# Two-layer graph network on one core: loads and VectorE work of the node stage reordered, gathers of both table parts in one matmul, TensorE loop over unit pairs, softmax reductions on TensorE

### What is the reference?

```python
h = relu(layernorm(x))
# layer 0
msg = relu(bn(relu(bn(h))[src] @ w1 + b1))
kern = (relu(edge_attr_128 @ kw1 + kb1) @ kw2 + kb2).reshape(-1, 65, 64)
msg = einsum('ejk,ek->ej', kern[:, 1:], msg) + kern[:, 0]
update = relu(bn(segment_sum(msg * edge_weight[:, None], dst, 500)))
x = x + bn(update @ w2 + b2)
# layer 1, 8 heads of 32
h = relu(layernorm(x))
q, k, v = (h @ W + b for W, b in ((Wq, bq), (Wk, bk), (Wv, bv)))
alpha = softmax((q[dst] * (k[src] + edge_attr_64 @ We + be)).sum(-1) / sqrt(32), axis=0)
out = x + segment_sum(v[src] * alpha, dst, 500) + bias      # dst and src are the two rows of one list, swapped here
```

### Which lines change?

In the node stage the sync queue loads the first edge block and two of the three parts of the source rows early, VectorE no longer waits for GpSimd's constants, and the weights of later stages leave this stage: Tbd is loaded in the edge stage and awaited at unit 6, Wq, Wk, Wv and We are loaded in node stage 1. The addition of a constant row to the residual moves from GpSimd to VectorE in node stage 1. In the edge stage one matmul of 128 columns gathers both table parts where two of 64 columns accumulated them; VectorE adds the parts where ScalarE copied their sum. TensorE's program has a loop over three pairs of units and the last five units unrolled, where all eleven were unrolled. In the scores stage the value table is stored in eight pieces during the first eight blocks. In the values stage the two reductions over partitions go to TensorE, and the division by the total is applied when the transposed result is copied from PSUM.

```diff
+            load_edges(sp, a, s, 0, 0)
             sp.wait_ge(win_ready, 1)
...
+            sp.wait_ge(rows_ready, 1)
+            sp.dma_start(src_d.rearrange("(g a) -> g a", a=C4 * P), srf[:, :, :].rearrange("g a e -> g (a e)")).then_inc(src_out, 16)
...
+            srow = src_d.rearrange("(k s e) -> s k e", s=SUBS, e=SUB * P)[0:1, :, :]
+            for j, ks in enumerate(SROW_PARTS[:2]):
+                sp.dma_start(s.srows[:, ks, :], srow[:, ks, :].to_broadcast([NP, ks.stop - ks.start, SUB * P])).then_inc(s.srows_in[j], 16)
+            load_edges(sp, a, s, 1, 1)
+            sp.dma_start(dst_d.rearrange("(g a) -> g a", a=C4 * P), drf[:, :, :].rearrange("g a e -> g (a e)")).then_inc(rows_out, 16)
+            sp.wait_ge(nodes_ready, 1)
...
-            for u in range(2):
-                load_edges(sp, a, s, u, u)
-            sp.wait_ge(rows_out, 48 + 16 * 2 * (VROW // D))
-            srow = src_d.rearrange("(k s e) -> s k e", s=SUBS, e=SUB * P)[0:1, :, :]
...
+            sp.wait_ge(rows_out, 32 + 16 * 2 * (VROW // D))
...
+            act.wait_ge(sqrt_in, 1)
+            act.activation(vr[:, :], vv[:, :], ACT.Sqrt).then_inc(vv_ready, 1)
...
             act.dma_start(mtab.rearrange("(b p) d -> p b d", p=NP), s.Mf[:, :, :]).then_inc(s.m_out, 16)
-            act.dma_start(s.Tbd[:, :, :].rearrange("p i j -> p (i j)"), a["Tbd"]).then_inc(s.t_in, 16)
-            for i, n in enumerate(("Wq", "Wk", "Wv")):
-                act.dma_start(s.W[:, :, i, :], a[n].rearrange("(k p) j -> p k j", p=P)).then_inc(s.w_in, 16)
-            for p in range(2):
-                act.dma_start(s.mv[p][0:DE1, :], a["We"]).then_inc(s.we_in, 16)
...
+            ch.link(nc.gpsimd.memset(s.ident[:, :], 0.0))
+            ch(nc.gpsimd.affine_select(out=s.ident[:, :], in_=s.ident[:, :], compare_op=ALU.not_equal, fill=1.0,
+                                       base=0, pattern=[[-1, P]], channel_multiplier=1))
...
-            pl.wait_ge(h_ready, 1)
-            ch(nc.gpsimd.tensor_tensor(s.xres[:, :, :], s.xres[:, :, :], cout[:, :].unsqueeze(1).to_broadcast([NP, NB, D]), ALU.add))
...
-            ve.wait_ge(pool, 6)
-            ch(nc.vector.tensor_copy(drf[:, :, :], dr[:, :, :]))
...
+            ch.link(nc.vector.tensor_copy(drf[:, :, :], dr[:, :, :]))
             ch(nc.vector.tensor_reduce(lo[:, :], drf[:, :, :], AX, ALU.min))
...
+            nc.vector.tensor_tensor(span[:, :], hi[:, :], lo[:, :], ALU.subtract).then_inc(win_ready, 1)
+            nc.vector.tensor_copy(srf[:, :, :], sr[:, :, :]).then_inc(rows_ready, 1)
...
+            ch.link(nc.vector.tensor_reduce(span1[:, :], spans[:, :], AX, ALU.max))
+            count_rounds(WIN, span1, s.rounds)
...
+            ve.wait_ge(vv_ready, 1)
+            nc.vector.reciprocal(vr[:, :], vr[:, :]).then_inc(vr_ready, 1)
...
         def _(sp):
+            for k in range(2, 4):
+                load_edges(sp, a, s, k, k)
+            ks = SROW_PARTS[2]
+            sp.dma_start(s.srows[:, ks, :], src_d.rearrange("(k s e) -> s k e", s=SUBS, e=SUB * P)[0:1, ks, :].to_broadcast([NP, ks.stop - ks.start, SUB * P]))\
+              .then_inc(s.srows_in[2], 16)
+            sp.dma_start(s.Tbd[:, :, :].rearrange("p i j -> p (i j)"), a["Tbd"]).then_inc(s.t_in, 16)
             with sp.Fori(0, rounds(sp)) as r:
-                for k in range(2, UNITS):
-                    if k >= 4:
-                        sp.wait_ge(hidT_done, r * UNITS + (k - 1))
+                for k in range(4, UNITS):
+                    sp.wait_ge(hidT_done, r * UNITS + (k - 1))
                     load_edges(sp, a, s, k, 2 + k % 2)
...
-                        for part in range(2):
-                            last = nc.tensor.matmul(s.ps[2][:, c * H0:(c + 1) * H0], ohT[k % 2][:, b, c * P:(c + 1) * P], s.Mt[:, b, part * H0:(part + 1) * H0],
-                                                    start=(b == 0 and part == 0), stop=(b == NB - 1 and part == 1))
+                        last = nc.tensor.matmul(s.ps[2][:, c * P:(c + 1) * P], ohT[p][:, b, c * P:(c + 1) * P], s.Mt[:, b, :],
+                                                start=(b == 0), stop=(b == NB - 1))
                 last.then_inc(g_done, 1)
...
-                    last = nc.tensor.matmul(s.ps[3 + q][half, at + KI * WIN:at + YW], hid[k % 2][:, q * 4 + c, :], maskw[:, (k * QUADS + q) * 4 + c, :],
+                    last = nc.tensor.matmul(s.ps[3 + q][half, at + KI * WIN:at + YW], hid[p][:, q * 4 + c, :], X[q][:, c, KH, :],
...
+                def unit(k, t, p, behind=None, more=2):
+                    for q in range(QUADS):
+                        sums(r, k, t, p, q)
+                        if q == 0 and more > 0:
+                            turned(r, k + 1, 1 - p)
+                        if q == 1 and more > 0:
+                            gathered(r, k + 1, 1 - p)
+                        if q == 2 and more > 1:
+                            hidden(r, k + 2, t + 1, p)
+                        if behind:
+                            behind(q)
+                with pe.Fori(0, SEG_END[0] // 2) as t:
+                    for p in range(2):
+                        unit(t * 2 + p, t, p)
+                for k in range(SEG_END[0], UNITS):
...
-                            last = apply_T(v, KJ * slot // slots, KJ * (slot + 1) // slots)
+                    def table(q):
+                        slot = (k - SEG_END[v]) * QUADS + q
+                        if slot == 0:
+                            pe.wait_ge(bt_kept, r * (UNITS * QUADS) + (SEG_END[v] * QUADS + QUADS))
+                            if v == 0:
+                                pe.wait_ge(s.t_in, 16)
+                                pe.wait_ge(ut_kept, r + 1)
+                        apply_T(v, KJ * slot // slots, KJ * (slot + 1) // slots)
+                    unit(k, k // 2, k % 2, table, UNITS - 1 - k)
                 pe.wait_ge(bt_kept, (r + 1) * (UNITS * QUADS) + QUADS)
                 apply_T(SEGS - 1, 0, KJ).then_inc(ut_done, 1)
...
-                keep_gathered(r, 0)
...
-                        if q == 1 and k + 1 < UNITS:
-                            keep_gathered(r, k + 1)
...
+                def add_parts(k):
+                    n = r * UNITS + k
+                    ve.wait_ge(g_done, n + 1)
+                    ve.wait_ge(bt_done, n * QUADS + 1)
+                    parts = s.ps[2][:, :].rearrange("p (c a j) -> p c a j", a=2, j=H0)
+                    nc.vector.tensor_copy(mglo[:, :, :], parts[:, :, 1, :]).then_inc(lo_kept, 1)
+                    ve.wait_ge(lo_kept, n + 1)
+                    nc.vector.tensor_tensor(mg[k % 2][:, 0:4, :], parts[:, :, 0, :], mglo[:, :, :], ALU.add).then_inc(g_kept, 1)
...
+                add_parts(0)
...
+                        if q == 2 and k + 1 < UNITS:
+                            add_parts(k + 1)
                         if k + 1 < UNITS:
                             outer(k + 1, q)
...
+            for i, n in enumerate(("Wq", "Wk", "Wv")):
+                sp.dma_start(s.W[:, :, i, :], a[n].rearrange("(k p) j -> p k j", p=P)).then_inc(s.w_in, 16)
+            for p in range(2):
+                sp.dma_start(s.mv[p][0:DE1, :], a["We"]).then_inc(s.we_in, 16)
...
+            ch.link(nc.vector.tensor_tensor(s.xres[:, :, :], s.xres[:, :, :], s.cout[:, :].unsqueeze(1).to_broadcast([NP, NB, D]), ALU.add))
...
+                    sp.dma_start(vtab[p, ds(t * NP, NP), :], s.vbd[:, p, ds(t, 1), :, :].rearrange("p b h x -> p (b h x)")[:, 0:VROW]).then_inc(s.v_out, 16)
...
-                blocks(sp, loads)
+                sp.wait_ge(s.v_ready, 1)
+                sp.wait_ge(s.v_out, r * VTAB_OUT + 1)
+                sp.sem_inc(waited_sp, 1)
+                with sp.Fori(0, NB) as t:
+                    for p in range(2):
+                        loads_and_table(t * 2 + p, t, p, 2)
+                for k in range(2 * NB, NBK):
+                    loads(k, k // 2, k % 2, min(2, NBK - 1 - k))
                 sp.sem_inc(starts_read, 1)
-                sp.wait_ge(s.v_ready, 1)
-                sp.wait_ge(s.v_out, r * 32 + 1)
-                for f in range(2):
-                    sp.dma_start(vtab[f, 0:N, :].rearrange("(b p) x -> p b x", p=NP),
-                                 s.vbd[:, f, :, :, :].rearrange("p b h x -> p b (h x)")[:, :, 0:VROW]).then_inc(s.v_out, 16)
...
-            pl.wait_ge(pm_ready, 1)
-            nc.gpsimd.partition_all_reduce(am[:, :], pm[:, :], P, bass.bass_isa.ReduceOp.max).then_inc(am_ready, 1)
...
-            pl.wait_ge(sm_ready, 1)
-            nc.gpsimd.partition_all_reduce(pm[:, :], sm[:, :], P, bass.bass_isa.ReduceOp.add).then_inc(total_ready, 1)
...
+            act.wait_ge(rsum_ready, 1)
             act.wait_ge(all_done, 1)
-            act.activation(outT[:, 0, :], s.ps[6][:, 0:N], ACT.Copy).then_inc(outT_kept, 1)
+            act.activation(outT[:, 0, :], s.ps[6][:, 0:N], ACT.Copy, scale=rsum[:, 0:1]).then_inc(outT_kept, 1)
...
+            pe.wait_ge(pm_ready, 1)
```

(67 more changed lines are left out.)

139 lines of the change are left out of this document (75 added, 64 removed).

### What did one profiled run look like?

The page is one execution under the profiler, slowest core; times in us unless marked ns, Lnnn a source line. Parts: engine busy times, 40 slices in busy tenths (PEclk is TensorE's granted clock), DMA queues, the critical chain, the costliest instruction groups (busy, mean ns, idle before and its releaser), DMA issues. The chain is left out here.

```text
span 529.6 us, 8481 instructions
## 1 busy us (share of the span) xinstructions
PE 396.8 (75%) x2373; PEld 296.6 (56%) x2373; DVE 317.0 (60%) x573; ACT 84.5 (16%) x150; POOL 232.4 (44%) x252
## 2 busy tenths in 40 slices
PE   0400699999999995273998899896015999999993
PEld 0100577878888994162997788785003555555551
DVE  1952324545223301254499999996567888888862
ACT  1100023232222110000010101010010222222220
POOL 1341767777777000302367777776102333333310
PEclk9999988888888689568799999998656999999997
DMA  4278553434311100104456666665300000000001
GB/s 119 62 215 193 165 142 101 128 94 137 84 27 24 5 1 0 49 6 137 140 150 183 183 185 179 186 191 183 95 21 0 26 27 25 26 26 25 25 20 39
DMA packets 30401, 47.96 MB, mean 91 GB/s; under 512 B 7698, under 2 KB 17636, under 8 KB 30249
## 3 DMA queue, kind: packets, MB, share of 16 engines
q1 hardware_dynamic: 20399, 29.14, 18.0%
q0 software_dynamic: 7040, 14.43, 10.8%
q10 hardware_dynamic: 2938, 4.08, 3.1%
HBM read 43.64 MB, written 3.98 MB: 90 GB/s over the span
## 5 line engine op out<-in xcount | busy, mean ns | idle before, releaser
L965 POOL DMA_INDIRECT qg<-qtab,idx x88 | 85.8, 975 | 65.3 <-ACT idx L978 29.0
L544 POOL DMA_INDIRECT mg<-mtab,src_i x88 | 91.2, 1037 | 34.9 <-issue 30.6
L1242 PE MATMUL psum<-oh,Z 128*128 128x500 f32 x264 | 73.9, 416 | 17.7 <-DVE Z L1158 11.7
L722 DVE TENSOR_TENSOR X<-hid,maskw 128x792 f32<-128x792 f32 x33 | 31.8, 984 | 84.5 <-ACT hid L666 46.8
L1242 PEld LDWEIGHTS psum<-oh,Z 128*128 128x128 f32 x264 | 47.6, 194 | 57.3 <-issue 36.9
L1285 DVE TENSOR_SCALAR oh<-iota_n,src_f 128x500 fp32r<-128x500 f32 x132 | 70.1, 586 | 14.9 <-PE psum L1242 14.9
L1158 POOL TENSOR_TENSOR Z<-aparts,maskv 128x256 fp32r x44 | 36.7, 836 | 81.3 <-PE psum L1242 66.9
L1013 PE MATMUL psum<-kwe,st 128*128 128x256 f32 x264 | 62.7, 389 | 12.7 <-DMA st<-in_ea 8.6
L1013 PEld LDWEIGHTS psum<-kwe,st 128*128 128x128 f32 x264 | 49.7, 194 | 22.5 <-DVE st L1035 8.9
L1001 PE MATMUL psum<-QT,ohT 125*128 125x256 f32 x352 | 48.1, 297 | 9.8 <-DVE ohT L1042 9.8
L1001 PEld LDWEIGHTS psum<-QT,ohT 125*128 125x128 f32 x352 | 45.8, 199 | 10.7 <-DVE ohT L1042 10.2
(11 more groups left out here) (167 smaller groups left out, 320.4 us busy)
## 6 DMA issues: line engine op xcount, KB each, us to landing
ea<-in_ea SPq DMA_DIRECT2D x11, 768.0 KB, 4.8
rows<-dst_d SPq DMA_DIRECT2D x33, 128.0 KB, 3.2
st<-in_ea SPq DMA_DIRECT2D x33, 128.0 KB, 3.5
vwin<-vtab SPq DMA_DIRECT2D x88, 32.0 KB, 2.0
Tbd<-in_Tbd ACTq DMA_DIRECT2D x1, 2176.0 KB, 27.0
vtab<-vbd SPq DMA_DIRECT2D x2, 1000.0 KB
srows<-src_d SPq DMA_DIRECT2D x1, 1750.0 KB
mg<-mtab,src_i POOLq DMA_INDIRECT x88
```

The lines of the kernel that those rows point to most:

```text
L544: pl.indirect_dma_start(mg[k % 2][:, q * 4 + c, :], None, mtab, bass.IndirectOffsetOnAxis(s.src_i[:, at:at + 1], 0))\
L965: pl.indirect_dma_start(qg[v][:, c, :], None, qtab, bass.IndirectOffsetOnAxis(idx[p][:, at:at + 1], 0))\
L1242: last = nc.tensor.matmul(s.ps[u][:, 0:N], Z[u][:, c, part, :], oh[u][:, c, :], start=(c == 0 and part == 0), stop=(c == AV - 1 and part = ...
```

### What were the times without the change?

| | |
|---|---|
| median of 3 runs | 534.36 us |
| profiled execution | 531.46 us, span 529.6 us, mean granted clock 0.888 |
| busy | PE 396.8, VectorE 317.0, GpSimd 232.4, ScalarE 84.5 us |

### What was expected?

Four stretches were taken to bound the kernel: start, edge loop, scores, values. Gains 15 + 14 + 5 + 10 + 1 = 45, and 2 where the edge stage ends, gave 534.4 - 47 = 487 us, range 472 to 503.

### Did it help?

The kernel now needs 5.1% less time.

The changed kernel takes 506.12 us (median of 5 runs, 502.65 to 512.57) beside 534.29 us (median of 5, 529.99 to 534.6) for the kernel before on the same chip: a ratio of 0.9486, 95% interval 0.9431 to 0.9541, some 28 us faster. The forecast was 487 us with a range up to 503, so the direction was right and the time lies 3 us above the range.

The account below looks back on a forecast made before the run.

Parts of the forecast that it names:

- Scores: Scores stage: the table store at its end holds back the last query gathers; spreading it over eight blocks gains 5 us.
- Start: Node stage before the edge stage: moving the weight and table loads ends it near 29 instead of 45; 14 to 16 us.
- Edge loop: Gather matmuls cost per instruction, so 176 of 128 columns should save 23 us; GpSimd's indirect loads leave 14.
- The rival, that columns are paid: Edge loop gathers: columns, not instructions, are paid, so the gathers save nothing; about 497 us; no separate chance given.
- The fear that VectorE's sum of the two parts would hold TensorE: Edge loop: VectorE's two new operations per unit cost TensorE 5 us in each of 11 units; 566 us; slower 0.02.
- End of the edge stage: Where the edge stage ends: the shorter TensorE program gains 2 us.
- Values: Values stage: GpSimd's 14 us without a wait is its program changing around the all-reduce; reduction on TensorE gains 10 us.
- The 1 us for the dropped scaling: End of the kernel: dropping the scaling there gains 1 us.

### Why was the forecast right in direction and 20 us too low?

The kernel went from 534.29 to 506.12 us, and in the profiled execution it got faster in three places: edge stage 0 by 12.8 us, the node stage ahead of it by 10.8 and the step from scores to values by 8.5. The scores stage became 7.7 us longer, which takes back more than a fifth of that, because the value table, stored in pieces among its loads, holds up the next window of keys. The forecast had counted 47 us; the profiled span fell by 22.9 and the median by 28. Of the missing 24 us of span, 12.7 lie in the scores, 4.2 at the start, 3.3 at the end of the edge stage, 1.5 and 1.2 in the transition to the values and in the loop, the rest in the last stretch.

**Scores: the step that failed.** The forecast read the table store at the end of the stage as what held back the last query gathers, and counted 5 us for spreading it over eight blocks. The opposite came: the stage went from 142.2 to 149.9 us. The wait that the forecast pointed at, 3.39 us ahead of the last product of queries and keys, is still there with 4.17 us, though no piece is stored in the last three blocks. With the store put back at the end, and all else as in the changed kernel, the stage took 142.3 us. In the kernel with half of the indirect loads left out the same edit took the stage from 149.5 to 143.0 us and the ratio to the kernel before from 0.9023 [0.8972, 0.9075] to 0.8825 [0.8769, 0.8882]. With the store at the end a block takes 10.4 us, and only the tenth 13.8 to 14.1; with the store in pieces the eight blocks that carry a piece take 10.3 to 13.4 us, 11.7 in the mean. In all seven profiled executions with pieces the stage takes 147.0 to 150.0 us, in the three with the store at the end 142.2 to 143.0. Some 3.4 us were won in the tenth block, and eight blocks paid 10.4 us for it (8 times 1.3). The way of it is in the waits: a piece of 250 KB stands in the sync queue ahead of the next window of keys. Over the whole stage the window lands 4.0 us after its issue (median of 11), with the store at the end 3.1. In the stretch 255 to 300 us it is 4.9; with the store at the end, 260 to 300 us, 3.3 us (issues: count, KB each, median us to landing):

```profile
kwe<-ktab SPq DMA_DIRECT2D x3, 64.0 KB, 4.9
```

```profile
kwe<-ktab SPq DMA_DIRECT2D x3, 64.0 KB, 3.3
```

TensorE needs that window at once. The chain of one block in the changed kernel's timeline (queue entries, then TensorE):

```profile
261.23 0.32 SPq L981 DMA_DIRECT2D vtab<-vbd  x1
...
264.88 0.48 SPq L974 DMA_DIRECT2D kwe<-ktab  x1
...
270.15 8.47 PE L1058 MATMUL psum<-kwe,st 128*128 128x256 f32 x24 [3.31 <-DMA kwe<-ktab]
```

All in all TensorE waits 12.5 us for the key window in this stage and VectorE 14.8 us for query rows; with the store at the end it is none and 9.6. The forecast looked at what the store delayed at the end, and not at which load would stand behind each piece in its new place. By the Trainium skill, "DMA: Bandwidth & Descriptors", section "Queues, rings and completion order", each DMA engine takes the descriptors of a ring in their order; the trace agrees, with 4.9 us to land behind a piece against 3.3 without. That the order in the queue does it, and not the bytes alone, is argued: VectorE's query rows come through GpSimd's queue and are waited for 5.2 us longer too, and no run stored the pieces from another queue.

**Start: right direction, the wrong next limit.** The forecast took away ScalarE's weight loads and counted on the edge stage from 29 us; its engines entered it at 39.4. VectorE was done with the node stage by 33.3 us, but the sync queue leaves the stage only after it has read back a small table of node numbers. It issues the two stores of that table at 22.74 us, and can issue the load behind them only at 38.07, when the stores have landed (the profile has 8.9 us of waiting for them). In the same queue two parts of the source rows and a block of edge data were issued just ahead of these stores (issues from 20 to 42 us: count, KB each, median us to landing):

```profile
ea<-in_ea SPq DMA_DIRECT2D x3, 768.0 KB, 10.3
...
srows<-src_d SPq DMA_DIRECT2D x1, 750.0 KB
srows<-src_d SPq DMA_DIRECT2D x1, 250.0 KB
...
node_d<-nodes SPq DMA_DIRECT2D x2, 1.5 KB
```

Two stores of 1.5 KB took some 15 us behind 1.7 MB. Behind that wait the queue waits 0.6 us more for four small stores of zeros, issued from 27.19 us on. With the weight loads put back into this stage the kernel took the same time (ratio 0.9494 [0.9423, 0.9564] against 0.9486) and GpSimd's first gather came at 42.3 us instead of 41.4. So these loads are no limit in the new order. That the store's place behind the big loads sets the 38 us is read from the trace; a run with another order was not made, and since the stores of zeros stand behind the same loads, moving the table alone would win little. Which part of the reordering brought the 10.8 us no run separates. The forecast also had GpSimd's 6.25 us before its first gather stay; they shrank to 1.14, with the weight loads back too, and took 5 us of the loss back. Why is not shown.

**Edge loop: the reason confirmed, the size not.** The forecast held that the price of a gather matmul is per instruction and not per column, and that GpSimd's indirect loads would let only 14 of the 23 us through. The gathers fell from 45.8 us (352 of 64 columns) to 27.5 (176 of 128 columns), the stretch by 12.8. Putting two narrow matmuls back cost 5 to 15 us (519.04 us in the median, 511.36 in the profiled execution). With half of the loads left out the kernel took 479.5 us (ratio 0.9023 [0.8972, 0.9075]), 25 to 28 us less, and in that kernel the narrow gathers cost 25 us (504.75 us): the wide gathers are worth their 18 us of TensorE time and more as soon as the loads let them. The rival, that columns are paid, falls with these numbers; its time would by the forecast's own sum be 487 + 14 = 501 and not 497.

The loads hold TensorE up where the forecast had it: its sums wait 15.8 us for them, 14.3 of these in the first six units, where before the change they waited 1.1 us in all and not for loads. GpSimd's run of 88 loads is as long as ever, 122.0 us against 119.9. What the change shortened is the work left when GpSimd is through with its loads: 14.4 us, where it was 29.3. That this makes 12.8 us, close to the 14 forecast, is in part luck. In four other profiled executions with the same edge loop (507.79 to 522.36 us long) TensorE waited 2.1 to 4.6 us for the last loads, its granted clock then stayed at 0.50 from 170 to 185 us, the work left took 22.2 to 23.4 us, and the stretch was only 3.6 to 5.7 us shorter than before. The forecast had no term for this, and how many of the other executions lose it isn't known. The fear that VectorE's sum of the two parts would hold TensorE fell away: its waits for that sum are 0.4 us.

**End of the edge stage: nothing gained.** The forecast gave 2 us to the shorter TensorE program. The gap from the last copy of edge stage 0 to the first work of node stage 1 was 8.8 us before and is 8.5; the 16 matmuls ahead of that copy took 5.40 us in place of 3.84.

**Values: the mechanism right, the size 1.5 us off.** The forecast read 14 us without a wait on GpSimd as the price around its all-reduce. With the all-reduce of the maximum put back alone the kernel took 519.4 us (ratio 0.963 [0.9554, 0.9705], 7.6 us more), the stretch from the scores to the first matmul of the values 25.6 us against 18.4, and the idle time without a wait, 5.71 us ahead and 12.43 us behind it, came back on GpSimd. What the idle time is made of is not shown. What remains is VectorE's own chain and the hand-overs to TensorE, a little longer than counted. The 1 us for the dropped scaling did not come: the last stretch takes 121.7 us, where it took 121.5.

### What carries over to other kernels?

Before a transfer is moved or cut into pieces, look at which load of the same queue will stand behind each of them, and when its user needs it: a store that costs one wait of 3.4 us at the end can cost 1.3 us in each of eight blocks. When a named limit is removed, follow the other queues to the end of the stage for the next one; here a small transfer that somebody waits for stood behind the bulk loads, and putting it ahead of them is the next thing to try. A saving on the busiest engine counts only up to the engine that feeds it, and a run that halves the feeder shows how much of it is held back.

### What did the hardware show beyond expectation?

Waits for the feeder can go with a loss longer than themselves. In the changed kernel TensorE waits 15.8 us for indirect loads, but the edge stage with half of the loads left out is 23 us shorter. The changed kernel's windows view of 5 us each shows where some of the rest may lie (us, then busy us and instructions of PE, PEld, DVE, ACT and POOL, granted clock, DMA share, GB/s):

```profile
100.00:105.00 5.00, 3.58 (x37) 1.89 (x33) 1.68 (x2) 2.12 (x4) 3.82 (x4) 0.77 0.48 134
105.00:110.00 5.00, 4.40 (x28) 4.03 (x29) 2.76 (x6) 0.52 (x1) 3.98 (x4) 0.57 0.22 71
110.00:115.00 5.00, 5.00 (x34) 3.10 (x35) 1.93 (x4) 1.07 (x2) 3.89 (x4) 0.50 0.16 30
115.00:120.00 5.00, 5.00 (x51) 4.38 (x48) 2.20 (x3) 1.57 (x4) 3.98 (x4) 0.91 0.61 180
...
145.00:150.00 5.00, 4.60 (x45) 3.75 (x37) 1.38 (x2) 1.75 (x4) 3.97 (x4) 1.00 0.73 256
150.00:155.00 5.00, 3.85 (x35) 3.73 (x36) 1.52 (x3) 0.52 (x1) 3.78 (x5) 0.85 0.38 114
155.00:160.00 5.00, 5.00 (x31) 4.41 (x31) 1.35 (x3) 0.52 (x1) 3.78 (x5) 0.50 0.16 23
160.00:165.00 5.00, 5.00 (x36) 4.35 (x35) 3.29 (x9) 0.52 (x1) 3.11 (x2) 0.63 0.28 16
165.00:170.00 5.00, 5.00 (x58) 4.62 (x57) 0.00 (x0) 1.04 (x2) 0.00 (x0) 1.00 0.03 4
```

Twice in these rows TensorE has gaps (busy 3.58 and 3.85 of 5 us), twice the granted clock then goes to 0.50, half of the full 2.4 GHz, and TensorE gets through 31 to 34 matmuls in 5 us instead of some 50. In the kernel with half of the loads the clock is 1.00 all the way from 80 to 154 us. By the Trainium skill, "TensorE: Matmul & The Clock Gate", section "HAM oscillation — how this bites in real kernels", waits for a DMA between groups of matmuls send the clock back to its lower level; these rows agree. So does the end of the edge stage in the four other executions, at 0.50 after a wait of 2.1 to 4.6 us; there the clock stayed at 0.50 from 170 to 185 us, though TensorE was busy for 4.5 us or more of every 5. This doesn't settle it: in the kernel before, the clock fell to 0.53 between 177 and 190 us, and as far as the profile shows TensorE had been busy without a gap from 80 us on. That half of the rows which GpSimd brings are zeros in the kernel with half of the loads is not what keeps its clock up, as with the same zeros and the narrow gathers it fell to 0.54 between 160 and 170 us. What the clock costs in the whole time stays open: the four runs with half of the loads have mean granted clocks of 0.889 to 0.920 and lie within 1.2 us of each other.

At full clock one unit's gathers took 3.76 us as 32 matmuls of 64 columns and 2.00 us as 16 of 128 columns: 117.5 and 125 ns each, so that doubling the columns cost 6%.
